# Narrow attention: order of SyncE's transfers in the first iteration, and a lead of 7 units in place of 10

### What is the reference?

```python
qkv = x @ W_qkv + b_qkv                       # (4, 1024, 3*128), 16 heads of 8
energy = jnp.einsum('bqhe,bkhe->bqhk', q, k)
attn = jax.nn.softmax(energy, axis=-1) / sqrt(E)
out = jnp.einsum('bihv,bvhd->bihd', attn, v)
return out.reshape(B, N, E) @ W_out + b_out
...
w = jax.nn.softmax(xf @ Wg + bg); top_w, top_idx = jax.lax.top_k(w, 2)
h = gelu(xf @ W1[e] + b1[e]); y = h @ W2[e] + b2[e]     # for each of 8 experts
```

### What does the change do?

The loads of item 1 come directly after the first shift, ahead of the scatter's own transfer; the expert weights are loaded at the end of SyncE's first item; GpSimd starts its scatter once the q and k of item 1 are there; LEAD is 7. In the state-space stage, which uses the same helper, nothing moves.

```diff
-    LEAD = 10
+    LEAD = 7
...
                     load_v(i + 1, 1 - slot)
+                if first:
+                    job.load(sp)
                 if not first:
                     store(i - 1, 1)
                 shift(i, slot, 1)
                 store(i, 0)
                 if not final:
                     shift(i + 1, 1 - slot, 0)
+                if first:
+                    job.load_weights(sp)
 
             sp.wait_ge(cleared, 5)
             load(0, 0)
             load_v(0, 0)
-            job.load(sp)
             shift(0, 0, 0)
             iterations(sp, body)
...
                 nc.gpsimd.memset(out[:, half, 0:1], 0.0).then_inc(stored[half], 1)
+            pool.wait_ge(loaded[1], DMA * LOADS)
             job.run(pool)
...
+
+    def load_weights(self, sp):
         self.weights.load(sp, self.weights_in)
...
             job.load(sp)
+            job.load_weights(sp)
```

### Where does the old version spend its time?

How to read it: one execution, slowest core, us unless ns; L and a number is a source line. 1 busy time by engine, 2 the same in 40 slices (tenths; PEclk the granted TensorE clock), 3 DMA queues, 4 the chain that set the end, 5 groups by cost and what they waited for, 6 DMA issues and landing times. The chain is left out here.

```text
span 4123.6 us, 63956 instructions
## 1 busy us (share of the span) xinstructions
PE 2990.2 (73%) x20107; PEld 1317.5 (32%) x20108; DVE 2493.7 (60%) x3634; ACT 1764.8 (43%) x2751; POOL 1370.3 (33%) x795
## 2 busy tenths in 40 slices
PE   4999999999999657995425999998971201906984
PEld 1333333333333353332211222222651101604662
DVE  5666666666666237888645899994333746324533
ACT  2555555555545204443105888887430200412332
POOL 1878777878787401000042000000014041060000
PEclk9999999999999878997557999999995555958965
DMA  2111111111111221000151111111112130121012
GB/s 72 31 47 40 47 40 47 40 47 42 45 45 42 98 103 48 1 0 2 79 151 34 26 34 28 31 30 26 46 57 63 46 105 14 43 54 35 10 34 62
DMA packets 247968, 190.15 MB, mean 46 GB/s; under 512 B 146199, under 2 KB 192143, under 8 KB 246152
## 3 DMA queue, kind: packets, MB, share of 16 engines
q1 hardware_dynamic: 236616, 164.09, 14.0%
q0 software_dynamic: 11264, 24.99, 2.1%
HBM read 104.31 MB, written 64.16 MB: 41 GB/s over the span
## 5 line engine op out<-in xcount | busy, mean ns | idle before, releaser
L309 POOL TENSOR_TENSOR attn_esum<-attn_esum,attn_prob 128x1024 f32<-128x1024 f32 x384 | 904.5, 2356 | 126.2 <-ACT attn_prob L460 105.3
L520 DVE TENSOR_REDUCE attn_half_max<-attn_peek 128x2 f32<-128x1024 f32 x512 | 627.0, 1225 | 439.0 <-PE attn_peek L347 439.0
L826 DVE TENSOR_REDUCE attn_half_max<-attn_peek 128x2 f32<-128x1024 f32 x512 | 589.1, 1218 | 146.4 <-PE attn_peek L746 83.4
L460 ACT ACTIVATE attn_prob<-attn_score 128x1024 f32<-128x1024 f32 x512 | 512.3, 1021 | 331.6 <-PE attn_score L330 330.9
L810 ACT ACTIVATE attn_prob<-attn_score 128x512 f32<-128x512 f32 x1024 | 556.0, 596 | 211.7 <-DMA experts_raw<-in_L_ffn_sh_up 138.2
L378 PE MATMUL attn_acc<-attn_prob,attn_v 128*64 128x512 f32 x2048 | 496.2, 605 | 0.1
L1816 POOL DMA_DIRECT2D sorted_y<-experts_y x28 | 21.2, 759 | 1041.5 <-DVE experts_y L1914 1041.5
L776 PE MATMUL attn_acc<-attn_prob,attn_v 128*32 128x256 f32 x4096 | 340.0, 405 | 9.1 <-ACT attn_out L802 7.7
L760 PE MATMUL attn_score<-attn_qe,attn_ke 49*128 49x512 bf16 x1024 | 206.8, 400 | 99.7 <-ACT attn_prob L810 39.2
L746 PE MATMUL attn_peek<-attn_ke,attn_qe 48*128 48x512 bf16 x1024 | 209.1, 405 | 51.1 <-DMA attn_ke<-k 39.1
L347 PE MATMUL attn_peek<-attn_hi 64*128 64x512 f16 x1024 | 200.0, 387 | 44.8 <-DVE attn_half_max L520 44.8
(11 more groups left out here) (449 smaller groups left out, 4693.1 us busy)
## 6 DMA issues: line engine op xcount, KB each, us to landing
attn_xb<-attn_x_all SPq DMA_DIRECT2D x66, 256.0 KB, 2.5
attn_invB<-inv SPq DMA_DIRECT2D x64, 256.0 KB, 4.1
o<-attn_out SPq DMA_DIRECT2D x32, 512.0 KB, 2.7
out_o<-o SPq DMA_DIRECT2D x8, 2048.0 KB
experts_x<-sorted_x SPq DMA_DIRECT2D x112, 64.0 KB, 1.8
sorted_y<-experts_y POOLq DMA_DIRECT2D x28, 256.0 KB, 2.7
attn_qe<-q SPq DMA_DIRECT2D x192, 32.0 KB
attn_ke<-k SPq DMA_DIRECT2D x192, 32.0 KB
```

The costliest lines, as they stand in the source:

```text
L309: nc.gpsimd.tensor_tensor(own, before, prob[:, u % NPROB, :, :], ALU.add).then_inc(added, 1)
L460: nc.scalar.activation(prob[:, u % NPROB, :, :], score[:, u % 2, :, :], ACT.Exp).then_inc(exped, 1)
L520: V.tensor_reduce(half_max[:, half, :, t], peek[:], AX.X, ALU.max, negate=True).then_inc(maxed, 1)
L826: V.tensor_reduce(half_max[:, half, PAIR * pair:PAIR * (pair + 1), t], peek[:, m % NPEEK, :, :], AX.X, ALU.max, negate=True).then_inc(maxe ...
```

### What were the times without the change?

| what | value |
|---|---|
| time, median of 3 (lowest, highest) | 4124.36 us (4118.59, 4128.01) |
| the profiled execution: time, span | 4125.23 us, 4123.6 us |
| maxima of this stage (L826), VectorE | 512 x 1218 ns, first 2117.7, last 2827.6 |
| exponentials of this stage (L810), ScalarE | 1024, first 2150.4, last 2853.1 |
| ScalarE busy from 2145 to 2165 us (20 us) | 2.17 us |
| ScalarE busy from 2345 to 2500 us (155 us) | 136.39 us; PE 143.74, VectorE 143.75 |
| granted TensorE clock, 2165 to 2210 us; 2345 to 2500 us | 0.50; 0.97 |
| TensorE's scores waiting for a shift, 2255 to 2860 us | 31.5 us in 16 waits |

### Did it help?

Run time went up by 0.93%.

The changed kernel takes 4158.87 us (4155.74 to 4162.76) beside 4120.6 us for the kernel before in the same series: ratio 1.0093, 95% interval 1.0079 to 1.0108, or 38 us slower. The profiled executions are 4158.4 and 4123.6 us long.

The account below looks back on a forecast made before the run. The prediction took the narrow attention as near balance between TensorE, VectorE and ScalarE, with one large hole under the scatter. It summed 4124 + 0 (hole) + 5 (weights) + 7 (lead) + 1 (ramp) = 4137 us, range 4105 to 4168.

Parts of the forecast that it names:

- main step: First item of the narrow attention: the scatter starts later, seven to ten units run free, then the same 60 us stall; net 0.
- the hole in the first item: From 2165 us, ScalarE busy 2.17 of 45 us under the scatter; costs about 60 us, claimed to move and not vanish.
- its rival: First item: loads landed, engines in full flow, scatter hardly slows them; 50 us back, 4085 us; faster overall given 0.25.
- The weights: SyncE's queue: 6 MB of expert weights ahead of the third iteration's loads; 0 to +10 us, 5 in the sum.
- The lead: Steady iterations: the earlier search waits for loads, net +0.5 us over 14 iterations, +7 us.
- the ramp: The longer ramp was claimed to cost about 1 us, since it fills a wait.
- The wait at unit 7: Steady iteration: first peek needing the next loads comes at 2379.8 us, loads land near 2382.2; a wait of 2.4 us.
- the wait for the shift at unit 16: Steady iteration: 1.8 us waiting for the shift behind SyncE's loads and stores, mostly replaced by the wait at unit 7.
- The way to the other side: First item: with loads landed and engines in full flow the scatter hardly slows them; 50 us back, 4085 us.

### Why was the prediction right in its total and wrong in its main step?

The prediction was 4137 us with a range of 4105 to 4168, slower; 4158.87 us were measured, inside the range, 22 us above the point. The forecast change was +13 us, the measured one 38 us, three times as much: that the time still fell into the range owes more to the width of the range, -19 to +44 us, than to the sum. It read the hole in the first item rightly as the scatter's doing and not as a wait for loads, and expected it to move. It was wrong on what the move costs. (The time for its rival, 50 us less, should by its own sum be 4087 us, not 4085.)

**Main cause.** While GpSimd issues its 64 indirect sends, some 82 us, the other engines nearly stand still; without the sends the changed kernel takes 4071.3 us, 86 to 88 us less. Beside the kernel with the scatter back at its old place and the weights late (4132.3 us), leaving the sends out is worth only 61 to 64 us. Before, the first send came at 2120 us, and for 24 us the search for maxima ran on beneath the scatter at full pace, so only 61 us were a hole. The change holds the first send back by 31 us. By then scores, exponentials and search are in full flow, the stall opens after 4 us and lasts 83 us. With the weights at their old place and the scatter late the kernel took 4143.2 us beside 4118.2; with the lead alone changed it took 4120.7. So 22.5 of the 38 us are the scatter's late start, which is the main cause.

**The step that failed: "the first seven to ten units run free, then the same 60 us stall follows. Net 0."** Seven to ten units did run free, but most of them had run before the scatter started and owed it nothing. What was taken from the old order, 20 us of the scatter beneath work that goes on, was not given back. The step took the 24 us between first send and hole for a delay that every scatter brings along. After, it was 4 us; with the scatter held until four items were scored it was again some 4 us, and the item took 122.1 us in place of 41.

**The weights, given 0 to 10 us and counted as 5: 12 to 13 us.** The mechanism was right, the size too small. In the kernel after, the 12 loads of item 2's queries took 16.45 us to issue where 5 is usual, TensorE stood 13.92 us for these loads, and the item took 53.4 us in place of 41 to 44. With the scatter early and the weights late the kernel took 4132.3 us beside 4120.7 with both early. The Trainium skill, DMA: Bandwidth & Descriptors, section Queues, rings and completion order, states that each DMA engine consumes the descriptors of a queue's ring in ring order. By that rule loads issued behind 6 MB wait for it, and the trace agrees with its wait of 13.92 us.

**The lead, +7 us for 14 items and +1 us for the ramp: 2.5 us with the old order (interval -2.5 to +7), 5 to 6.5 us with the new one.** The wait at unit 7 was given as 2.4 us and is some 2 us; it does replace the wait for the shift at unit 16, 21.9 us of the one for 20.9 us of the other over eleven items. A steady item became 0.4 us longer, near the 0.5 us of the forecast. The second and third item, where the old wait had been longer (3.2 and 3.4 us), became shorter by 2.9 and 0.6 us; that gain was left out. The longer search ahead of the first scores fills a wait, as foreseen: with the lead alone the loads of item 2 begin 0.7 us later after the first peek.

**The way to the other side**, that with loads landed and engines in full flow the scatter hardly slows them, is the opposite of what was found: full flow is where it stalls them most.

Counted from the kernel with the lead alone, the parts nearly add up: 22.5 us for the late scatter (4143.2 less 4120.7), 11.6 for the late weights (4132.3 less 4120.7) and 2.5 for the lead (4120.7 less 4118.2) make 36.6 of the 38 us.

**What stays open** is how the sends stall the engines, and why they spare them for 22 to 25 us when the scatter starts ahead of or early in the search, 16 to 18 us when it starts late in it, and only 4 us in full flow. The traffic of the weights is not the reason: without it the 24 us stayed. Nor is it a fixed time or a fixed place. One idea is that the engines live for a while on instructions at hand and run out of them while the scatter holds up the next. The Trainium skill, Runtime: NRT & Kernel Launch, section Instruction fetch mechanics, states that each engine's sequencer refills its instructions through a DMA queue of its own. Two traces speak against it. With the scatter held until four items were scored, the profile's two instruction queues carried nothing in the item before the scatter and nothing for 360 us behind the stall, with all engines at full pace, and one packet of 8 KB within the stall: by these records the stalled engines needed next to no refill. And with the first send at 2105 us the stall opened after 22 to 25 us, although the search had begun only 11.7 us after that send. No run set out to test the idea.

What the traces do show is a pace. In the stalled search a maximum comes every 5.60 us, and TensorE has two weight loads and two matmuls to start for it, which makes 1.40 us apiece; VectorE's chain of tiny instructions in the state-space stage, which ran at one per 0.19 us when its scatter began, fell to one per 1.40 us. An estimate from these: if every engine gets one instruction started per 1.40 us, a unit in full flow, with 24 such records of TensorE, takes 34 us. Late in the stall two units of the changed kernel began 31.5 us apart, ahead of them 5.7 and 14.1 us. That would be why full flow suffers most, but no run varied the number of instructions, so it is not shown.

### What carries over to other kernels?

Before moving background work, ask what runs beside it now, and what the stretch it moves into would have done without it. A stall that is 60 us long where it stands is not a constant: here the scatter's cost was about its whole length of 82 us less what ran freely beneath its start, so it belongs beside the thinnest work, as early as its data allow. A transfer of megabytes put into the queue of the small loads that pace a loop holds the next of them up (12 us here); give it a stretch in which that queue has nothing urgent behind it.

### What did the runs show of the hardware?

- Indirect sends of 128 rows from GpSimd, one every 1.28 us, stall TensorE, VectorE and ScalarE and slow SyncE's issues (12 loads in 13.64 us in place of some 4 to 5), though the DMA engines are busy only 0.14 to 0.27 of the time. In one stretch of 20 us with 16 sends TensorE, VectorE and ScalarE did nothing at all.
- The stalled engines do not compute more slowly, they start late. In the kernel before, a maximum still took 1.23 us and a pair of exponentials 1.09 us, but ScalarE sat idle 10.11 us ahead of each of two pairs and 31.15 us ahead of a third:

```profile
2161.59 1.09 ACT L810 ACTIVATE attn_prob<-attn_score 128x512 f32<-128x512 f32 x2 [10.11 <-DMA experts_raw<-in_L_ffn_sh_up]
2172.79 1.09 ACT L810 ACTIVATE attn_prob<-attn_score 128x512 f32<-128x512 f32 x2 [10.11 <-DMA experts_raw<-in_L_ffn_sh_up]
2205.03 1.09 ACT L810 ACTIVATE attn_prob<-attn_score 128x512 f32<-128x512 f32 x2 [31.15 <-DMA experts_raw<-in_L_ffn_sh_up]
```

  The releaser named there is a load of a stage long done: a sign that the profile saw no real one.
- The Trainium skill, SBUF — State Buffer, section Who interferes with whom, states that VectorE's tensor_reduce never contends with GpSimd on trn2. The trace agrees as far as durations go: the first 16 maxima took 18.19 us with the scatter beside them (before) and 18.20 us without it (after), and a maximum within the stall took the same 1.23 us. TensorE and ScalarE stall as well, so this is something other than a lock on the port that VectorE and GpSimd share.
- TensorE's granted clock was 0.50 (1.2 GHz) in the hole and 1.00 (2.4 GHz) in the 4 us ahead of it, and behind the hole still 0.50 from 2238 to 2242 us and 0.67 to 2250, so the first units there are slow as well.
